# Routed experts: tokens fetched and results added by indirect DMA instead of one-hot matmuls

### Which function is being tuned?

```python
def _L1_ffn_ref(hidden_states, router_w1, router_w2, w1, w2, w3):   # b=16, s=128, d=256, e=16, cap=64
    router_logits = jax.nn.silu(hidden_states @ router_w1) @ router_w2
    expert_probs = jax.nn.softmax(router_logits.transpose(0, 2, 1), axis=-1)
    expert_weights, token_indices = jax.lax.top_k(expert_probs, cap)
    expert_weights = expert_weights / (expert_weights.sum(-1, keepdims=True) + 1e-09)
    expert_inputs = jax.vmap(lambda h, i: h[i])(hidden_states, token_indices)
    gate = jax.nn.silu(jnp.einsum('becd,edf->becf', expert_inputs, w1))
    value = jnp.einsum('becd,edf->becf', expert_inputs, w2)
    expert_out = jnp.einsum('becf,efd->becd', gate * value, w3)
    weighted = expert_out * expert_weights[..., None]
    def combine(idx, vals):
        return jnp.zeros((s, d), vals.dtype).at[idx.reshape(-1)].add(vals.reshape(-1, d))
    return jax.vmap(combine)(token_indices, weighted)

# h: [s, b, f]
h = _L0_tok_ref(x, ...)
h = h + _L0_attn_ref(_layernorm(h, axis=-1), ...)
h = h + _L0_ffn_ref(_layernorm(h, axis=-1), ...)
h = h + _L1_attn_ref(_layernorm(h, axis=-1), ...)
h = h + _L1_ffn_ref(_layernorm(h, axis=-1), ...)   # the change acts here
return h
```

### What was edited?

The normalised tokens are stored to memory by the router stage (xn_d, fp32), and h is stored to the output there. GpSimd starts, for each half, four indirect DMAs that fetch 128 rows each, and four that add 128 result rows each to the output in memory; the indices are places in memory instead of places in a tile. TensorE turns the fetched rows with fp32 transposes. The one-hot matrices, takes, puts, the adds to h, the split of the results in high and low part, and the final store are gone. The results have three banks of PSUM instead of two.

```diff
 # the layer norm of this stage (whole=True): xn has all 16 tiles, the three bf16 parts are gone
-                if self.keep:
-                    wait(dve, self.rest_ok, s - 3)
...
-                if self.keep and z >= 2:
-                    self.third(dve, z - 2)
...
-            if self.keep:
-                act.copy(self.keep[0][:, s, :], self.xn[:, s % 4, :]).then_inc(self.kept, 1)
-                if s >= 1:
-                    self.second(act, s - 1)
...
 # build_router
+            for odd in range(2):
+                pool.iota(base[CAP * odd:CAP * odd + CAP, :], pattern=[[2 * P, S // 2]], base=odd * P,
+                          channel_multiplier=0, allow_small_or_imprecise_dtypes=True).then_inc(base_ok, 1)
...
+            sync.dma_start(out.rearrange("s b f -> b s f"), h[:]).then_inc(h_stored, 16)
+            for i in range(CH):
+                sync.wait_ge(norm.xn_ok, 4 * i + 4)
+                sync.dma_start(xn_d[4 * i:4 * i + 4].rearrange("s b f -> b s f"), norm.xn[:, 4 * i:4 * i + 4, :])\
+                    .then_inc(xn_stored, 16)
+            sync.wait_ge(h_stored, 16)
+            sync.wait_ge(xn_stored, 16 * CH)
...
-                dve.tensor_copy(slot_i[rows, :, :].rearrange("p (b odd) e -> p b odd e", odd=2)[:, :, odd, :],
-                                src[:, 1, :, odd, :]).then_inc(slots_ok, 1)
+                dve.tensor_tensor(slot_i[rows, :, :], src[:, 1, :, odd, :],
+                                  base[rows, :].unsqueeze(2).to_broadcast([CAP, S // 2, E1]), ALU.add)\
+                    .then_inc(slots_ok, 1)
...
 # build_ffn1; HALF = NB // 2 = 4
-        p_y = [sp.ps(f"p_y{i}", [P, BANK]) for i in range(2)]
-        p_take, p_put = sp.ps("p_take", [P, BANK]), sp.ps("p_put", [P, BANK])
+        p_y = [sp.ps(f"p_y{i}", [P, BANK]) for i in range(HALF - 1)]
+        p_turn = sp.ps("p_turn", [P, BANK])
...
         @block.gpsimd
         def _(pool):
-            def mark(out, e, par, s, made):
-                pool.tensor_scalar(out, c["iota_p"][:], place[par][:, s:s + 1], None, ALU.is_equal)\
-                    .then_inc(made, 1)
...
+            def slots(e, b):
+                return bass.IndirectOffsetOnAxis(ap=slot_i[:, b, e:e + 1].bitcast(U32), axis=0)
+
+            def gather(e, cc):
+                n = 2 * e + cc
+                wait(pool, turned, 2 * n - 2)
+                for q in range(HALF):
+                    pool.indirect_dma_start(out=rows[cc][:, q, :], out_offset=None, in_=rows_d,
+                                            in_offset=slots(e, HALF * cc + q)).then_inc(rows_in[cc], 16)
+
+            def scatter(e, cc):
+                n = 2 * e + cc
+                for q in range(HALF):
+                    b = HALF * cc + q
+                    pool.wait_ge(y_ok, 4 * n + q + 1)
+                    wait(pool, added[b], 16 * e)
+                    pool.indirect_dma_start(out=out_rows, out_offset=slots(e, b), in_=y[cc][:, q, :], in_offset=None,
+                                            compute_op=ALU.add).then_inc(added[b], 16)
+
+            for cc in range(2):
+                gather(0, cc)
+            for e in range(E1):
+                for cc in range(2):
+                    if e + 1 < E1:
+                        gather(e + 1, cc)
+                    scatter(e, cc)
+            for b in range(NB):
+                pool.wait_ge(added[b], 16 * E1)
...
         @block.tensor
-            def turn_put(e, par, i, bank=p_take):
...
-            def take_tiles(e, par, cc, k, bank=p_take):
...
-            def put_back(e, par, cc, q):
...
+            def turn(e, cc, k, bank=p_turn):
+                n = 2 * e + cc
+                pe.wait_ge(rows_in[cc], 64 * e + 64)
+                if bank is p_turn:
+                    wait(pe, xe_lo_ok, 2 * n + k)
+                for q in range(HALF):
+                    mm = pe.transpose(bank[:, q * P:(q + 1) * P], rows[cc][:, q, k * P:(k + 1) * P],
+                                      c["ident"][:])
+                mm.then_inc(turned, 1)
...
                         expand(par, cc, n, f, 0, p_gate, silu_ok, gate_made)
-                        if f < 3:
-                            put_last(e, par, before, cc, f)
                         expand(par, cc, n, f, 1, p_value, hid_ok, value_made)
                         if cc == 0 and f % 2:
-                            take_tiles(e, par, 1, f // 2)
+                            turn(e, 1, f // 2)
                         elif more and f % 2:
-                            take_tiles(e + 1, 1 - par, 0, f // 2)
+                            turn(e + 1, 0, f // 2)
...
+                    wait(pe, y_ok, 4 * n)
+                    pe.wait_ge(hid_lo_ok, 4 * n + 3)
+                    for q in range(HALF - 1):
                         reduce(par, q, (0, 1, 2), False)
                     pe.wait_ge(hid_lo_ok, 4 * n + 4)
+                    for q in range(HALF - 1):
                         reduce(par, q, (3,), True).then_inc(y_made, 1)
-                    if more:
-                        turn_put(e + 1, 1 - par, cc)
-                    put_last(e, par, before, cc, 3)
-                    for q in range(2, 4):
-                        pe.wait_ge(y_lo_ok, 4 * n + q - 1)
-                        reduce(par, q, (0, 1, 2, 3), True).then_inc(y_made, 1)
+                    pe.wait_ge(y_ok, 4 * n + 1)
+                    reduce(par, HALF - 1, (0, 1, 2, 3), True).then_inc(y_made, 1)
...
         @block.scalar
-                        act.activation(y_hi[:, q, :], p_y[q % 2][:, 0:F], ACT.Copy,
...
+                        wait(act, added[HALF * cc + q], 16 * e)
+                        act.activation(y[cc][:, q, :], p_y[q % (HALF - 1)][:, 0:F], ACT.Copy,
+                                       scale=weight[par][:, HALF * cc + q:HALF * cc + q + 1]).then_inc(y_ok, 1)
...
         @block.vector
-            def add(cc, m, q):
...
-                dve.tensor_tensor(h[:, s:s + 2, :], h[:, s:s + 2, :], p_put[:].rearrange("p (b f) -> p b f", b=2),
-                                  ALU.add).then_inc(added, 1)
...
-                        dve.scalar_tensor_tensor(y_lo[:, q, :], p_y[q % 2][:, 0:F],
...
 # build
-            sync.dma_start(out.rearrange("s b f -> b s f"), h[:]).then_inc(stored, 16)
-            sync.wait_ge(stored, 16)
```

More of the change, by code:

```diff
@@ L302, with __init__ @@
 class Norm:
-    def __init__(self, sp, c, h, mv, x_hi, x_lo, grouped, bank, keep=None):
-        self.c, self.h, self.x_hi, self.x_lo, self.grouped, self.keep = c, h, x_hi, x_lo, grouped, keep
+    def __init__(self, sp, c, h, mv, x_hi, x_lo, grouped, bank, whole=False):
+        self.c, self.h, self.x_hi, self.x_lo, self.grouped = c, h, x_hi, x_lo, grouped
         self.mv = mv
+        self.slots = S if whole else 4
         self.var = sp.sb("ln_var", [P, S])
@@ L315, in __init__ @@
         self.rstd = sp.sb("ln_rstd", [P, S])
-        self.xn = sp.sb("ln_xn", [P, 4, F])
+        self.xn = sp.sb("ln_xn", [P, self.slots, F])
         self.bank = bank
@@ L341, in vector @@
             if s < S:
-                wait(dve, self.turned, s - 3)
-                if self.keep:
-                    wait(dve, self.rest_ok, s - 3)
-                dve.tensor_scalar(self.xn[:, s % 4, :], self.h[:, s, :], self.mv[:, s, 0:1],
+                if self.slots < S:
+                    wait(dve, self.turned, s - 3)
+                dve.tensor_scalar(self.xn[:, s % self.slots, :], self.h[:, s, :], self.mv[:, s, 0:1],
                                   self.rstd[:, s:s + 1], ALU.subtract, ALU.mult).then_inc(self.xn_ok, 1)
@@ L1461, in cut_lo, with build_router @@
         dve.tensor_tensor(lo, raw, hi.bitcast(F32), ALU.subtract).then_inc(self.lo_ok, 1)
-def build_router(nc, c, h, stats, xn, slot_i, slot_w, weights, r1_d, r2_d):
+def build_router(nc, c, h, stats, xn_d, out, slot_i, slot_w, weights, r1_d, r2_d):
     HALVES = S * E1 // P
@@ L1485, in build_router @@
         twice = sp.sb("twice", [P, 2, HALVES, 2, CAP])
+        base = sp.sb("base", [P, S // 2])
         p_norm = [sp.ps(f"p_norm{i}", [P, BANK]) for i in range(2)]
@@ L1493, in build_router @@
         shifted, exped, steps = sp.sem("shifted"), sp.sem("exped"), sp.sem("steps")
-        none_ok, half_ok = sp.sem("none_ok"), [sp.sem(f"half_ok{i}") for i in range(HALVES)]
+        base_ok, half_ok = sp.sem("base_ok"), [sp.sem(f"half_ok{i}") for i in range(HALVES)]
         twice_ok, slots_made, slots_ok = sp.sem("twice_ok"), sp.sem("slots_made"), sp.sem("slots_ok")
+        xn_stored, h_stored = sp.sem("xn_stored"), sp.sem("h_stored")
         block = ctx.enter_context(nc.Block())
@@ L1499, in _ @@
         def _(pool):
[L1500 to L1506, removed]
+            for odd in range(2):
+                pool.iota(base[CAP * odd:CAP * odd + CAP, :], pattern=[[2 * P, S // 2]], base=odd * P,
+                          channel_multiplier=0, allow_small_or_imprecise_dtypes=True).then_inc(base_ok, 1)
+            pool.wait_ge(base_ok, 2)
+            pool.wait_ge(r1_hi_ok, 1)
```

(148 more changed lines are left out.)

38 lines of the change are left out of this document (6 added, 32 removed).

### Where does the old version spend its time?

The page is one execution under the profiler, slowest core; times in us unless marked ns, Lnnn a source line. Parts: engine busy times, 40 slices in busy tenths (PEclk is TensorE's granted clock), DMA queues, the critical chain, the costliest instruction groups (busy, mean ns, idle before and its releaser), DMA issues. The chain is left out here.

```text
span 1646.5 us, 32259 instructions
## 1 busy us (share of the span) xinstructions
PE 1532.0 (93%) x11630; PEld 1330.9 (81%) x11630; DVE 1091.3 (66%) x2277; ACT 710.1 (43%) x1257; POOL 417.0 (25%) x602
## 2 busy tenths in 40 slices
PE   6899999997999997899998469999999999999996
PEld 5689999986789996678877358888888888888886
DVE  4557888888575556577778856666666666666653
ACT  2344444452454452234443634444444444444442
POOL 6300000000000000300000475555555555555510
PEclk9799999998799999799999689999999999999998
DMA  2200000000100000100000111111111111111101
GB/s 58 81 7 14 8 14 6 0 1 2 52 20 20 25 0 18 35 8 2 1 1 1 42 47 35 37 39 38 38 38 38 38 38 38 38 38 38 38 0 52
DMA packets 14822, 43.18 MB, mean 26 GB/s; under 512 B 3465, under 2 KB 6034, under 8 KB 12562
## 3 DMA queue, kind: packets, MB, share of 16 engines
q1 hardware_dynamic: 13458, 39.95, 7.4%
q0 software_dynamic: 1280, 2.11, 0.5%
HBM read 39.95 MB, written 2.10 MB: 26 GB/s over the span
## 5 line engine op out<-in xcount | busy, mean ns | idle before, releaser
L68 PE MATMUL f_p_y<-f_w_hi,f_hid_hi 128*128 128x256 f32 x800 | 231.1, 289 | 2.2 <-DVE all_h L1030 1.3
L1703 POOL TENSOR_SCALAR f_flat<-all_iota_p,f_place 128x128 bf16<-128x128 f32 x240 | 157.7, 676 | 282.8 <-DVE f_place L1885 282.8
L68 PE MATMUL f_p_y<-f_w_lo,f_hid_hi 128*128 128x256 f32 x800 | 224.6, 281 | 0.0
L68 PE MATMUL f_p_y<-f_w_hi,f_hid_lo 128*128 128x256 f32 x800 | 224.4, 280 | 0.0
L1703 POOL TENSOR_SCALAR f_put<-all_iota_p,f_place 128x128 fp32r<-128x128 f32 x256 | 174.8, 701 | 14.8 <-DVE f_place L1885 14.8
L1855 ACT CAST f_hid_hi<-f_hid 128x512 fp32r<-128x512 f32 x128 | 79.5, 621 | 185.8 <-DVE f_hid L1923 185.7
L68 PEld LDWEIGHTS f_p_y<-f_w_hi,f_hid_hi 128*128 128x128 f32 x800 | 151.2, 189 | 7.7 <-issue 2.1
L68 PEld LDWEIGHTS f_p_y<-f_w_lo,f_hid_hi 128*128 128x128 f32 x800 | 151.3, 189 | 1.2
L68 PEld LDWEIGHTS f_p_y<-f_w_hi,f_hid_lo 128*128 128x128 f32 x800 | 151.1, 189 | 0.0
L1928 DVE TENSOR_TENSOR f_hid_lo<-f_hid,f_hid_hi 128x512 fp32r<-128x512 f32 x128 | 91.7, 717 | 69.2 <-ACT f_hid_hi L1855 66.6
L1923 DVE TENSOR_TENSOR f_hid<-f_p_value,f_silu 128x512 f32<-128x512 f32 x128 | 88.2, 689 | 67.7 <-PE f_p_value L68 67.7
(11 more groups left out here) (313 smaller groups left out, 4250.8 us busy)
## 6 DMA issues: line engine op xcount, KB each, us to landing
f_w<-in_f_w SPq DMA_DIRECT2D x16, 1024.0 KB, 4.8
f_w<-in_f_w SPq DMA_DIRECT2D x16, 512.0 KB, 3.6
f_w_raw<-in_f_w SPq DMA_DIRECT2D x9, 512.0 KB, 3.5
a_w_raw<-in_a_w SPq DMA_DIRECT2D x8, 256.0 KB, 2.6
out<-all_h SPq DMA_DIRECT2D x1, 2048.0 KB, 7.6
a_wv<-in_a_wv SPq DMA_DIRECT2D x5, 256.0 KB
a_wo<-in_a_wo SPq DMA_DIRECT2D x1, 1024.0 KB, 8.4
a_wqk<-in_a_wqk SPq DMA_DIRECT2D x4, 256.0 KB, 3.3
```

Of the source, the lines that this page charges most:

```text
L68: mm = pe.matmul(out, lhs, rhs, start=first and n == 0, stop=last and n == len(pairs) - 1)
L1703: pool.tensor_scalar(out, c["iota_p"][:], place[par][:, s:s + 1], None, ALU.is_equal)\
```

### How fast was the old version?

| | |
|---|---|
| time of the profiled execution | 1648.24 us |
| its span | 1646.5 us |
| granted TensorE clock, mean | 0.962 |
| PE busy | 1532.0 us (93%) |
| DVE / ACT / POOL busy | 1091.3 (66%) / 710.1 (43%) / 417.0 us (25%) |
| chain that ended last | PE 41%: f_p_y 11%, f_p_gate 11%, f_p_value 11%, f_p_put 4%, f_p_take 4% |
| final store of h, 2048 KB | 7.6 us to landing |

### What was expected?

It took TensorE to set the time, without idle time in the experts; 1648 us less 93 in the loop and 7 at the end gave about 1548, predicted as 1549 us, between 1534 and 1585 us.

### Faster or slower?

Change in run time: -6.3%.

The kernel takes 1543.69 us (median of 4 runs, 1542.93 to 1544.8) against 1648.07 us before (median of 4, 1647.45 to 1648.59): a ratio of 0.9367, with a 95% interval of 0.9351 to 0.9384. That is 104.4 us less.

What follows compares the result with a forecast made beforehand.

Steps and rivals of the forecast that it cites:

- The loop: 32 expert halves on TensorE: takes and puts give way to eight transposes, about 18.1 us a half, 93 us less in all.
- hand-overs: On TensorE in each half: a few remain beside products and transposes, within the forecast half of about 18.1 us.
- The end: After the last product with w3: activation, last indirect DMAs and landing take about 8 us instead of 15.5, 7 us less.
- The router and the first fetch: Before the loop: fewer router passes save a few microseconds; the first fetch's four issues and landing give about as much back.
- The sum: Whole kernel: 1648 less 93 for the loop and 7 for the end, about 1548 us.
- The way to the other side: GpSimd or its queue: at 3 us per adding or scattered DMA, about 1740 us; chance of slower 0.09.

### Why was the prediction right, and where its terms were off?

**The main cause.** The kernel became 104.4 us faster because TensorE, which was busy without a gap at the full clock in the experts (granted clock 1.00 from 1000 to 1500 us, before and after), lost 3.81 us of one-hot matmuls in each half of an expert (puts 1.96, takes 1.42, turns of the index matrix 0.43) and got 0.71 us of transposes. The mean of sixteen halves fell from 20.92 to 17.70 us, and the 32 halves from 666.5 to 567.4 us, 99.1 of 103.5 us of the two spans' difference. That TensorE's work is the time was shown by adding to it: with each transpose done twice a half became 0.75 us longer for 0.88 us of more transposes, and the kernel took 1568.11 us, 24.4 us more.

**The loop.** The prediction gave 93 us, 2.9 per half; it was 99.1. The mechanism held, and three of its sizes were off. It made a half of 18.1 us from 16.7 us of products, about 1 us of transposes and a few hand-overs; measured are 16.99 us of products, 0.71 us of transposes and no idle time between them. It put a transpose at 0.11 to 0.14 us, from a pair of 0.44 us that included start and end. In a run they start 0.108 us apart, but the next product starts 0.03 us after the last of a group, so four cost 0.36 us and eight 0.7 us, not 0.9 to 1.1. It priced the 48 products with w3 at the pace of puts, 0.115 us, while they start 0.122 us apart, 0.3 us more per half. And the hand-overs, some 0.4 us of its sum, cost nothing that the timeline shows. The first two errors, 0.3 us each, cancelled. The saving was then 3.22 us per half in the steady state, 0.12 of it in the products that stayed (see the pace of products in the last section). Thirty-two times that would be 103 us; it is less because the first half gained nothing (19.55 us before, where it had no puts yet, 20.08 after, with a slow start).

The Trainium skill, "TensorE: Matmul & The Clock Gate", Part 4, gives about 275 ns for a bf16 transpose of 128x128 in one kernel's context. The trace has 0.27 us as the duration of one fp32 transpose, but what it adds to the time is the distance to the next start, 0.09 us on average. Woven in groups of four between products they left the granted clock at 1.00 from 1000 to 1500 us.

**The end.** It gave 7 us less and got 1.9: from the last product to the end 13.6 us instead of 15.5. This term was mis-sized by forgetting what follows the landing. The last adding DMA starts 4.4 us after the last product and lands 3.8 us later, which is near the 8 us predicted; the span then goes on for 5.3 us, and of these 4.8 are a DRAIN instruction of GpSimd, which the profile does not count as busy. The last adding DMA, and the drain behind it (shortest, median and longest in ns, then first and last start), in the kernel after:

```profile
1533.91 1.57 POOL L1679 DMA_INDIRECT out<-f_y,f_slot_i  x1 [0.30 <-issue]
```

```profile
L1614 POOLq DRAIN  x1: 4784/4784/4784, 1538.0 to 1538.0; - x1
```

With the adding DMAs left out, GpSimd's last work is the last fetch. Its drain begins there with the issue of the last four fetches, 59 us before the end, and lies under the products; from the last product to the end it is 1.0 us:

```profile
L1614 POOLq DRAIN  x1: 7410/7410/7410, 1473.5 to 1473.5; - x1
```

So the drain costs time only where GpSimd's last work ends the kernel. It took 4.8 us in each of the three kernels whose GpSimd had issued 256 indirect DMAs in the experts and had nothing left to do, and 6.5 us in the one with 384. What it does in that time is open.

**The router and the first fetch.** It said that the two cancel. The router gained 6.9 us and the way to the first product lost 3.8. That way is four issues of 1.26 us and a landing, and TensorE is idle for 10.0 us until the rows are there. In the kernel after, the first products then start 0.43 us apart, eleven times, at the lower clock of 1.2 GHz (granted 0.5 from 933 to 967 us):

```profile
962.05 0.79 PE L68 MATMUL f_p_gate<-f_xe0hi,f_w_hi 128*128 128x512 f32 x1 [1.40 <-DVE f_xe0lo L1802]
962.64 0.63 PE L68 MATMUL f_p_gate<-f_xe0lo,f_w_hi 128*128 128x512 f32 x1
963.07 0.63 PE L68 MATMUL f_p_gate<-f_xe0hi,f_w_lo 128*128 128x512 f32 x1
```

In the kernel before they started 0.23 us apart, since the granted clock had risen at 962.6 us, under the takes ahead of them. So the loop also contains about 2.4 us of a slow start. With each transpose done twice, sixteen transposes follow the same idle time, with the same 1.4 us of idle time between them and the products, and there the granted clock rose at 962.4 us, before the first product, whose followers start 0.23 us apart:

```profile
963.06 0.50 PE L68 MATMUL f_p_gate<-f_xe0hi,f_w_hi 128*128 128x512 f32 x1 [1.40 <-DVE f_xe0lo L1802]
963.40 0.40 PE L68 MATMUL f_p_gate<-f_xe0lo,f_w_hi 128*128 128x512 f32 x1
963.64 0.39 PE L68 MATMUL f_p_gate<-f_xe0hi,f_w_lo 128*128 128x512 f32 x1
```

In that run the clock rose with nothing but transposes behind it since the idle time of 10 us, and the 1.4 us did not prevent it. Why it had not risen yet after eight transposes stays open.

**The sum.** That the total, 1549 us, came within 6 us of 1543.69 is in part luck: the loop brought 6 us more than it was given, router and first fetch together 3 us more, and the end 5 us less.

**Which part of the change brought it.** With the fetch by indirect DMA alone, and the results still put back by matmuls, the kernel took 1620.7 us, 27 us less than before. The prediction had one sum for both parts. The part that fetches gives only 24 us in the loop. It takes away 1.85 us of takes and index turns per half and brings 0.71 us of transposes, but TensorE then waits 0.5 us more for VectorE, at the place where the index turn (0.43 us) had stood. The part that adds through memory gives the other 75 us, by difference.

**The third bank.** Without the puts nothing fills the time in which ScalarE empties a result's bank. The prediction did not price it. With two banks the changed kernel took 1553.25 us, so the third is worth 9.6 us: with two, TensorE stands still for 0.26 us in a half, before the third result.

**The way to the other side.** It named GpSimd: at 3 us for an indirect DMA the kernel would be slower. An adding DMA does cost more than a fetching one, 1.57 us against 0.98 at the median, each with 0.30 us to the next; together some 13 us in a half of 17.7, and GpSimd waits 4.5 to 4.7 us per half for results. With each adding DMA doubled (one run) GpSimd's queue ran without a gap, its twelve DMAs of a half took 20.1 to 21.1 us, and the kernel 1634.4 us, nearly all of the gain gone. The condition was real; it was about 4.5 us per half away. No sign is left that the adds' traffic slows TensorE: without them the 32 halves took 571.6 us, not less than the 567.4 with them.

**What the adds rely on.** The Trainium skill, "DMA: Bandwidth & Descriptors", Rules for kernel authors, says that an accumulating DMA beside another access of the same bytes can lose the other's write, so that the earlier one's semaphore has to be waited for. The kernel does so per index tile. An adding DMA lands 3.9 us after its issue and the next to the same rows comes two halves, 35 us, later, so the wait costs nothing here. No run here shows a lost write.

### What carries over to other kernels?

Where TensorE is full and one-hot matmuls only move rows, price them by the distance of starts in the timeline, and compare with what a DMA needs in the issuing engine's queue per stage, with its gap; both must fit, and adding DMAs cost more issue time than fetching ones. When work that fills a wait is removed, look at which wait it had hidden: a small filler (0.43 us) turned into a wait of about its own size when it went alone, and a third bank was worth 9.6 us when the rest went. At the start of such a loop, count the DMA's issue, its landing and the clock at which TensorE then starts; at the end, count the issue, the landing and the issuing engine's drain, which here was free only where other work still ran.

### What did the runs show that was not expected?

- After the last adding DMA has landed, the span goes on for 5.3 us, 4.8 of them a drain of GpSimd; without these DMAs the drain is hidden and the span ends 1.0 us after the last product.
- The pace of products. Back-to-back 512-column matmuls do not start equally far apart in all kernels at the same granted clock of 1.00: 0.2347 us before and 0.2348 with the fetch alone, 0.2336 without the adds, 0.2311 after, 0.2305 with the transposes doubled. Over 48 x 32 of them the 0.0036 us between before and after are 5.5 us; the products with w3 went the other way, by 2 us. The three kernels with adding DMAs, two banks or three, are the fast ones, and leaving out these DMAs alone took the pace from 0.2311 to 0.2336, although the DMA engines were then busy 0.22 instead of 0.48 of the time. The cause stays open.
- The adding DMA costs GpSimd 1.57 us at the median, with single ones to 2.17 us; the fetching one of the same 128 rows 0.98 us, with single ones to 1.45 us.
